# Second convolution of all four graphs in 512-column products, and the last graph's residual formed like the others'

**Profile.** How to read it: one execution, slowest core, us unless ns; L and a number is a source line. 1 busy time by engine, 2 the same in 40 slices (tenths; PEclk the granted TensorE clock), 3 DMA queues, 4 the chain that set the end, 5 groups by cost and what they waited for, 6 DMA issues and landing times.

```text
span 73.1 us, 1642 instructions; the slowest of 8 cores (72.3 to 73.1 us)
## 1 busy us (share of the span) xinstructions
PE 64.9 (89%) x468; PEld 60.3 (82%) x468; DVE 58.6 (80%) x217; ACT 45.1 (62%) x130; POOL 17.2 (23%) x58
## 2 busy tenths in 40 slices
PE   1996498999989999999999999999999999889800
PEld 1994287999879999999999999999999889658600
DVE  0163779989999999959294999897989899999950
ACT  0600399535889948256508353269839899999920
POOL 5995100192730000000000600401122643300000
PEclk9999999999999999999999999999999999999999
DMA  0998999898100000000000000000000000000223
GB/s 7 260 157 268 287 333 317 283 336 266 50 4 0 0 0 4 0 9 0 0 0 0 0 0 9 0 0 0 0 0 4 0 0 9 0 0 0 88 85 114
DMA packets 2888, 5.29 MB, mean 72 GB/s; under 512 B 320, under 2 KB 1728, under 8 KB 2880
## 3 DMA queue, kind: packets, MB, share of 16 engines
q1 hardware_dynamic: 2592, 4.99, 23.2%
q10 hardware_dynamic: 288, 0.20, 0.9%
HBM read 4.66 MB, written 0.52 MB: 71 GB/s over the span
## 4 chain that ended last, share of the span: by engine, by line
PE 68%; DVE 10%; DMA 7%; issue 5%; ACT 3%; POOL 1%; ACTq 1%; DVEq 1%; POOLq 0%
PE bank L1097 24%; DMA smalls<-small_dram 7%; PE bank L1041 6%; PE bank L1039 6%; PE bank L1040 6%; PE bank L1237 5%; PE bank L1090 5%; PE bank L1233 2%; PE bank L1082 2%; POOL rstd L384 1%; PE bank L1050 1%; PE bank L1056 1%; DVE msg L303 1%; DVE xn L868 1%; DVE edge L849 1%
## 5 line engine op out<-in xcount | busy, mean ns | idle before, releaser
L389 POOL TENSOR_TENSOR var<-mv,eps 128x2 f32<-128x2 f32 x4 | 0.9, 218 | 27.2 <-DVE mv L816 27.2
L1045 PE MATMUL bank<-ident 128*128 128x128 f32 x26 | 4.8, 367 | 1.5 <-POOL ident L423 1.5
L1045 PEld LDWEIGHTS bank<-ident 128*128 128x128 f32 x26 | 4.6, 279 | 1.5 <-POOL ident L423 1.5
L1258 PE MATMUL bank<-r_t,raw 128*128 128x128 f32 x32 | 5.3, 292 | 0.3 <-ACT raw L218 0.3
L1097 PE MATMUL bank<-cv_hi,c_wl 128*128 128x256 f32 x34 | 5.4, 289 | 0.0
L1097 PE MATMUL bank<-cv_hi,c_wh 128*128 128x256 f32 x34 | 5.3, 285 | 0.0
L395 POOL TENSOR_TENSOR imag<-mag,half 128x2 f32<-128x2 f32 x4 | 3.1, 775 | 8.9 <-ACT adjT L530 8.9
L1097 PE MATMUL bank<-cv_lo,c_wh 128*128 128x256 f32 x34 | 5.1, 288 | 0.0
L1258 PEld LDWEIGHTS bank<-r_t,raw 128*128 128x128 f32 x32 | 4.1, 190 | 1.1 <-ACT raw L218 0.9
L221 ACT ACTIVATE hT<-bank 128x256 f32<-128x256 f32 x4 | 1.5, 385 | 5.6 <-PE bank L1050 5.5
L1097 PEld LDWEIGHTS bank<-cv_hi,c_wl 128*128 128x128 f32 x34 | 4.6, 189 | 0.1
(11 more groups left out here) (180 smaller groups left out, 230.5 us busy)
## 6 DMA issues: line engine op xcount, KB each, us to landing
adjT<-adj_t_dram SPq DMA_DIRECT2D x2, 512.0 KB, 9.2
adj_in<-adj_dram SPq DMA_DIRECT2D x2, 512.0 KB, 11.9
raw<-w_taps_dram SPq DMA_DIRECT2D x3, 256.0 KB, 6.6
g_w<-w_gates_dram SPq DMA_DIRECT2D x1, 576.0 KB, 9.9
out_dram<-msg SPq DMA_DIRECT2D x4, 128.0 KB, 2.0
x_in<-x_dram SPq DMA_DIRECT2D x3, 128.0 KB, 6.8
raw<-w_taps_dram SPq DMA_DIRECT2D x1, 320.0 KB, 6.0
mids<-mid_dram SPq DMA_DIRECT2D x1, 196.0 KB, 4.6
```

The source lines that it names most:

```text
L1045: pe.matmul(bank[:, n, 0:P], ident[:, :], ident[:, :], start=True, stop=True)
L1258: last = pe.matmul(bank[:, BANK_PV[NT * b + t], 0:D], probT[b][:, m, t * P:(t + 1) * P], h2b[b][:, m, :], start=(m == 0), stop=(m == NT - 1))
```

**Old kernel.**

| | before |
|---|---|
| time, median of 3 | 74.87 us (74.78 to 76.64) |
| span of the profiled execution, slowest core | 73.1 us (its own time is not listed apart from the three above) |
| TensorE products / weight loads busy | 64.9 us (89%) / 60.3 us (82%) |
| VectorE busy | 58.6 us (80%) |
| ScalarE busy | 45.1 us (62%) |
| GpSimd busy | 17.2 us (23%) |
| granted TensorE clock, dies 0 and 1 | 1.000 and 0.992 |
| DMA | 5.29 MB, nearly all in the first 21 us |
| chain of waits, by engine | TensorE 68%, VectorE 10%, DMA 7%, issue 5% |

**Computes.**

```python
h = relu(ln(x))
c = relu(bn1(conv1d(h.T, conv1_w)))               # 1 tap
c = relu(bn2(conv1d(c, conv2_w, pad=8)) + h.T)    # 17 taps, 128 -> 128 channels
s = h @ w_se.T + b_se                             # 3 columns
A = exp(-dist2(s, s)) * adj
n = A @ relu(h @ w_msg.T + b_msg)
gi, gh = [c.T, n] @ w_ih.T + b_ih, h @ w_hh.T + b_hh
r, z = sigmoid(gi_r + gh_r), sigmoid(gi_z + gh_z)
x = x + (1 - z) * tanh(gi_n + r * gh_n) + z * h   # first residual
h2 = relu(ln(x))
S = (h2 @ W_a) @ (h2 @ W_a).T                     # scores
S = leaky(S / (norm * norm.T), -0.2)
x = x + elu(softmax(where(adj > 0, S, -9e15)) @ h2 + bias)
```

**Change tried.**

- The second convolution works on all four graphs at once: 78 products of 512 columns, with the common, odd and even sums in a PSUM bank each. It starts behind the first convolution of all four graphs and ends ahead of the first gate.
- x of graphs 2 and 3 is loaded by one DMA on the ScalarE queue, third there; before, two DMAs stood on the SyncE queue behind the taps. GpSimd forms their layer norm's power in one instruction.
- The power for the batch-norm constants is an instruction of its own (`norm_power`); before, it was part of graph 1's.
- `LATE` is empty: graph 3's residual is formed by `residual1`, `stats2`, `aggregates2`, `xn2_`, `gruT_` and `h2T_` as the other graphs' is.
- `hn` has a PSUM bank of its own (`BANK_HN`), banks and the order of all engines are new, and helpers are split into steps (`embedding`, `norm_consts`, `split_bias`, `moments1`). There is one warm-up product less.

```diff
-LATE = (3,)
+LATE = ()
-X_PARTS = (1, 1, 1, 1)
+X_GROUPS = ((0,), (1,), (2, 3))
-        common, hb = two("common", [P, G, H]), two("hb", [P, G, N])
-        cv_hi, cv_lo = (two(n, [P, 3, G, REACH + H + REACH], f32r) for n in ("cv_hi", "cv_lo"))
+        common, hb = sb("common", [P, B_CORE, H]), each("hb", [P, N])
+        cv_hi, cv_lo = (sb(n, [P, 3, B_CORE, REACH + H + REACH], f32r) for n in ("cv_hi", "cv_lo"))
...
-            load_x(2)
-            load_x(3)
...
+            def norm_power():
+                pool.wait_ge(bn_step, 1)
+                pool.wait_ge(half_made, 1)
+                pool.tensor_tensor(bn_r[:, :], bn_v[:, :], half[:, 0, :], ALU.pow).then_inc(bn_step, 1)
...
-            act.dma_start(x_in[1][:, :, :], x[1]).then_inc(x_loaded[1], 16)
+            act.dma_start(x_in[1], x1_in).then_inc(x_loaded[1], 16)
             act.dma_start(smalls[:, :], small).then_inc(small_loaded, 16)
+            act.dma_start(x_all[:, 2:4, :, :], x23).then_inc(x_loaded[2], 16)
...
-            def conv2_common(k, part, term):
-                pe.wait_ge(c1_hi_done, G * (k + 1))
+            def conv2_common(part, term, first=False, last=False):
+                pe.wait_ge(sums_split[part], SUMS_LO if term == LH else SUMS_HI)
+                pe.wait_ge(c1_hi_done, B_CORE)
                 pe.wait_ge(pads_made, 1)
-                pe.wait_ge(sums_split[part], SUMS_LO if term == LH else SUMS_HI)
                 if term == HL:
-                    pe.wait_ge(c1_lo_done[k], 1)
-                last = terms(ps_cols(BANK_COMMON[k]), c2_sh, c2_sl, cv_hi[k][:, 0], cv_lo[k][:, 0], term,
...
+                    for k in range(PAIRS):
+                        pe.wait_ge(c1_lo_done[k], 1)
+                mm = terms(ps(BANK_COMMON), c2_sh, c2_sl, cv_hi[:, 0], cv_lo[:, 0], term,
+                           [(m, m) for m in range(*SUM_PARTS[part])], first, last)
...
             pe.wait_ge(ident_made, 1)
-            warm(13, 0)
+            warm(12, 0)
             hT_(0)
-            pe.wait_ge(hT_done[0], 1)
+            conv1(0)
             hT_(1)
-            conv1(0)
+            messages(0)
             conv1(1)
-            messages(0)
+            hT_(2)
+            hT_(3)
+            pe.wait_ge(c1_done, 1)
             messages(1)
-            conv2_common(0, 0, HH)
...
+            conv1(2)
+            pe.wait_ge(c1_done, 2)
+            conv1(3)
+            messages(2)
+            messages(3)
+            pe.wait_ge(c1_done, 3)
+            conv2_common(2, HH, first=True)
...
+            conv2_even(1, LH, last=True)
+            conv2_odd(0, HL)
+            conv2_odd(1, LH, last=True)
+            pe.wait_ge(n_lo_done, 1)
+            gate_z_h(0)
...
-            centered_base(3)
-            x1_base(3)
...
-            x1_share(3)
...
-            x1_keep(3)
-            centered_share(3)
...
-            centered_keep(3)
...
-            row_scale(3)
...
+            gruT_(3)
...
+            h2T_(3)
```

More of the change, by code:

```diff
@@ L42, with build @@
 W_MSG, W_A, W_BIAS, NMID = 0, SE_EVEN, SE_EVEN + D, 2 * SE_EVEN + D
[L45 to L59, removed]
+BANK_HT = (0, 1, 3, 4)
+BANK_CONV1 = (0, 1, 3, 1)
+BANK_MSG = (2, 0, 4, 5)
+BANK_SIDES = (6, 5)
+BANK_DIST = (6, 6, 5, 4)
+BANK_NMP = (2, 1, 4, 6)
+BANK_COMMON = 3
+BANK_CONV2 = 0
+BANK_HN = (0, 4, 5, 4)
+BANK_R = (6, 7, 2, 6)
+BANK_ZI = (2, 3, 7, 5)
+BANK_GRU = (4, 4, 2, 6)
+BANK_H2T = (2, 6, 4, 5)
+BANK_XP = (7, 6, 4, 5)
+BANK_SCORE = (7, 5, 2, 7, 4, 7, 5, 4)
+BANK_IMAG = (5, 6, 6, 3)
 BANK_RROW = (0, 0, 0, 0)
-BANK_PROB = (4, 7, 5, 1, 3, 1, 0, 5)
-BANK_PV = (7, 3, 5, 4, 3, 1, 0, 5)
-def build(nc, x, adj, adj_t, small, mid, att_in, w_taps0, w_taps1, w_taps2, w_taps3, w_gates, out):
+BANK_PROB = (2, 7, 3, 2, 6, 7, 3, 1)
+BANK_PV = (2, 7, 1, 2, 6, 7, 3, 1)
+def build(nc, x0, x1_in, x23, adj, adj_t, small, mid, att_in, w_taps0, w_taps1, w_taps2, w_taps3, w_gates, out):
     fp32 = mybir.dt.float32
@@ L243, in d_hi, with hb_sum, n_rounded @@
             eng.wait_ge(pads_made, 1)
-            rounded(eng, cv_hi[k][:, 1:3, :, REACH:REACH + H + 1], c1_diff[k][:, :, :, :]).then_inc(d_split[k], 1)
+            rounded(eng, cv_hi[:, 1:3, pair(k), REACH:REACH + H + 1], c1_diff[:, :, pair(k), :]).then_inc(d_split[k], 1)
         def d_lo(eng, k):
             eng.wait_ge(d_split[k], D_HI)
-            eng.tensor_tensor(cv_lo[k][:, 1:3, :, REACH:REACH + H + 1], c1_diff[k][:, :, :, :],
-                              cv_hi[k][:, 1:3, :, REACH:REACH + H + 1].bitcast(fp32),
+            eng.tensor_tensor(cv_lo[:, 1:3, pair(k), REACH:REACH + H + 1], c1_diff[:, :, pair(k), :],
+                              cv_hi[:, 1:3, pair(k), REACH:REACH + H + 1].bitcast(fp32),
                               ALU.subtract).then_inc(d_split[k], 1)
[L252 to L257, removed]
+        def hb_sum(eng, b):
+            eng.wait_ge(common_done, 1)
+            eng.tensor_tensor(by_parity(hb[b][:, :]), by_parity(hT[b][:, :]),
+                              common[:, b, :].unsqueeze(2).broadcast_to([P, H, 2]), ALU.add).then_inc(hb_done, 1)
+        def n_rounded(eng, b):
+            eng.wait_ge(nmp_mm, b + 1)
+            rounded(eng, n_hi[b][:, :], ps_cols(BANK_NMP[b])).then_inc(n_hi_done[b], 1)
         def messages_out(eng, b):
@@ L369, in _, with rstd1_ @@
                 store(b)
-            for b in range(B_CORE):
-                sp.wait_ge(stored[b], 16)
+            sp.wait_ge(stored, 16 * B_CORE)
         @block.gpsimd
         def _(pool):
-            def rstd1_(b):
-                pool.wait_ge(mv1_done, b + 1)
+            def rstd1_(n):
+                of = slice(X_GROUPS[n][0], X_GROUPS[n][-1] + 1)
+                pool.wait_ge(mv1_done, X_GROUPS[n][-1] + 1)
                 pool.wait_ge(eps_made, 1)
-                pool.tensor_tensor(var1[b][:, 0:NT], mv1[b][:, :, 1], eps[:, :], ALU.add).then_inc(var1_done, 1)
-                pool.wait_ge(var1_done, b + 1)
+                pool.tensor_tensor(var1[:, of, :], mv1[:, of, :, 1], eps[:, of, :], ALU.add).then_inc(var1_done, 1)
+                pool.wait_ge(var1_done, n + 1)
@@ L414, in late_constants, with identity @@
                 last.then_inc(late_consts, 1)
-            def dist_pads(k):
-                for side in (dl[k], dr[k]):
+            def identity():
+                pool.memset(ident[:, :], 0.0).then_inc(ident_zero, 1)
+                pool.wait_ge(ident_zero, 1)
+                pool.affine_select(out=ident[:, :], in_=ident[:, :], compare_op=ALU.not_equal, fill=1.0,
+                                   base=0, pattern=[[-1, P]], channel_multiplier=1).then_inc(ident_made, 1)
+                pool.memset(eps[:, :, :], LN_EPS).then_inc(eps_made, 1)
+                pool.memset(half[:, :, :], -0.5).then_inc(half_made, 1)
@@ new lines, in conv_pads, with dist_constants @@
+            def conv_pads():
+                pool.memset(c1[:, :, 0:N + 2:N + 1], 0.0)
+                pool.memset(c1_diff[:, 1, :, H:H + 1], 0.0)
+                for padded in (cv_hi, cv_lo):
+                    pool.memset(padded[:, :, :, 0:REACH].bitcast(fp32), 0.0)
+                    last = pool.memset(padded[:, :, :, REACH + H:REACH + H + REACH].bitcast(fp32), 0.0)
+                last.then_inc(pads_made, 1)
+            def dist_constants():
+                for k in range(PAIRS):
+                    last = pool.memset(lr[k][:, :, :, :], 0.0)
+                last.then_inc(dist_zero, 1)
+                pool.wait_ge(dist_zero, 1)
+                for k in range(PAIRS):
+                    pool.memset(lr[k][:, :, 1, LR - 4:LR - 2], -0.5)
+                    last = pool.memset(lr[k][:, :, 0, LR - 2:LR], -0.5)
+                last.then_inc(dist_consts, 1)
@@ L418, in dist_pads @@
+            def dist_pads():
+                for side in (*dl, *dr):
                     last = pool.memset(side[:, :].bitcast(fp32), 0.0)
                 last.then_inc(dist_padded, 1)
[L421 to L443, removed]
+            identity()
@@ L595, in _ @@
-            candidate_tanh(0)
-            dist_operands(1)
-            exp_dist(2)
-            n_hi_(2)
-            update(1)
+            sums_rounded(act, 3)
+            gate_rounded(act, 0)
+            d_hi(act, 1)
+            messages_out(act, 1)
+            d_hi(act, 0)
+            h_rounded(act, 3)
+            gate_rounded(act, 2)
+            common_()
+            dist_operands(0)
+            h_rounded(act, 2)
+            exp_dist(0)
+            exp_dist(1)
+            c_rounded(act, 0)
@@ L600, in _ @@
+            update(0)
+            dist_operands(1)
+            messages_out(act, 2)
+            n_rounded(act, 1)
+            hn_(0)
+            reset(0)
+            exp_dist(2)
+            exp_dist(3)
+            candidate_tanh(0)
+            update(1)
+            hn_(1)
             reset(1)
+            n_rounded(act, 2)
+            candidate_tanh(1)
+            n_rounded(act, 3)
             hn_(2)
-            candidate_tanh(1)
-            common_(1)
```

(326 more changed lines are left out.)

503 lines of the change are left out of this document (162 added, 341 removed).

**Forecast.** TensorE was taken to bound 11.9 to 62.9 us and VectorE the end behind it. Savings of 4.4 us less losses of 2.0 us gave 2.4 us, from 74.87 to about 72.5 us, range 70.2 to 75.4 us.

**Outcome.** New time over old: 1.062, so slower.

| | before | after |
|---|---|---|
| time, median | 74.97 us (4 runs) | 79.47 us (79.14 to 79.96, 4 runs) |
| ratio, 95% interval | | 1.062 [1.058, 1.067] |
| span of the slowest core | 73.1 us | 77.4 us |
| TensorE products / VectorE busy | 64.9 / 58.6 us | 65.8 / 62.0 us |
| mean granted clock, dies 0 and 1 | 1.000, 0.992 | 0.971, 0.966 |

The kernel became 6% slower. The last two lines hold the case: on core 4, the slowest of both profiled executions, the second convolution starts 8.35 us later, all behind it is 4.1 us shorter, and the difference is the 4.3 us of the spans. (The first product is 0.9 us ahead of the 11.90 us at which the chain of the kernel before took the convolution up.)

A forecast was written before the change was run, and what follows sets the result against it.

The forecast's parts named there:

- will wait about 1 us more there: Ahead of the second convolution, which waits for all four graphs: TensorE, idle 1.35 us before, loses about 1 us more.
- The second convolution in 512-column products: TensorE's second convolution: 78 products at about 0.216 us replace 156 at 0.12 us, 16.8 against 18.7 us, at most 1.9 us less.
- The last graph's residual, formed like the others': TensorE-bound stretch: drops 2.9 us of product groups, adds two pairs of transposes of about 0.22 us, 2.5 us less.
- The 1 us charged for bunching: Gates follow the whole convolution, so VectorE and ScalarE have less in the middle and more at the end: 1 us lost.
- The rival named for the other side: At the end, four graphs' bunched VectorE work plus the last graph's longer chain outweigh TensorE's gain: 76.5 us; slower, chance 0.12.

**Why the prediction was wrong.**

The main cause of the loss: the second convolution of all four graphs can start only when x of graphs 2 and 3 is there and through its first layer norm, first convolution and split. That transfer of 256 KB, issued at 1.65 us, landed at 9.1 us on the slowest core. The first product of the convolution came at 19.37 us instead of 11.02 us, and everything behind it is a block of rigid length: 58.0 to 58.3 us on every core of the changed kernel and in the five runs that altered only its start, 62.1 us on the same core before. While it waited, TensorE was idle for 4.2 us between 7 and 14 us, and its granted clock fell to 0.50 until about 19 us. With the layer norm of graphs 2 and 3 taken from x that was there already (which makes their results wrong and only leaves the wait out), and GpSimd's memsets moved, the kernel took 73.65 us, ratio 0.977 [0.971, 0.983] to before, against 79.47 us and 1.062.

Point by point:

- The forecast was 72.5 us with 2.4 us gained; measured were 79.47 us. The step that failed is that TensorE "will wait about 1 us more there", ahead of the second convolution. The 8.35 us of later start hold 2.44 us of work that only moved ahead of it (transposes, first convolution and messages of graphs 2 and 3: 0.44 + 0.86 + 1.14 us, by the rows of the run in which nothing waited for their x), and nearly 6 us of loss: 2.9 us more idle time (4.2 against 1.35 us), the rest mostly work at half the clock. The estimate asked how long TensorE idles in the old schedule, and not when the last input lands in the new one. The transfer stands in the diff, third in ScalarE's queue, and a single x of 128 KB on the late part of the other queue already took up to 7.0 us before, on core 4. The fall of the clock had no term at all.
- The 5.8 us between 79.47 and 73.65 us have two parts. Waiting for the transfer, together with the clock that the wait costs, is 4.9 us (78.58 against 73.65 us). GpSimd's memsets, which the change had moved beside VectorE's layer norm, are 0.9 us (79.47 against 78.58 us), or 1.4 us by the ratios. The clock by itself, measured with the memsets left where the change had them, is 1.6 us, or 2.2 us by the ratios: with 17 more warm-up products in the waits the kernel took 77.85 us. That the order of VectorE, and not the arrival, held up the start is ruled out: with the memsets moved and graph 1's work ahead of the statistics of graphs 2 and 3 the time was 78.34 us, ratio 1.046, against 78.58 us and 1.044 with the memsets moved alone.
- The second convolution in 512-column products was to save up to 1.9 us, at 0.216 us each. They take 0.236 us (15 in 3.54 us), 18.4 us for 78 against 18.7 us for 156: the term was 0.3 us. The pace was read from records of 128x256 float32 products, another kind; both widths of the float32r products pass at 0.46 to 0.47 ns a column, although there are half as many weight loads for the same columns. So these loads had not limited the pace before.
- The last graph's residual, formed like the others', was to take 2.5 us from TensorE. Put alone into the kernel before, with an order of my own around it, it made it 1.5 us slower (76.78 us, ratio 1.020 [1.014, 1.025]). The 18 records dropped as the sum has it, but TensorE's busy time fell by only 1.0 us on core 5 (65.9 to 64.9 us); why not by more was not looked into. From 54 to 62.9 us TensorE was now idle for 2.5 us, since graph 3's layer norm on VectorE stood ahead of it, and its work moved behind that, where it lengthened the end. A full TensorE does not bound a stretch if what is taken out of it was there to shorten another engine's chain. What this part costs in the order of the whole change stays open.
- The 1 us charged for bunching, the gates of every graph following the whole convolution, was not isolated. Behind the convolution's start the changed kernel is 4.1 us shorter; 2.44 us of that is moved work, so 1.7 us is the true gain of all the rest together, out of the 2.8 us that the products at their measured pace (0.3 us) and the residual as forecast (2.5 us) would have given TensorE. That leaves room for about 1 us, argued and not shown.
- The rival named for the other side, bunched work on VectorE and the last graph's longer chain, gave 76.5 us. It is not the cause of this loss: with only the start altered, and all of the bunched work left as it was, the kernel took 73.65 us. Its second half is real in the old order, though, as the 1.5 us of the residual alone show.

Why the transfer takes 7.45 us was not tried out. In the trace the DMA engines are at 0.94 to 1.05 of their share from 7 to 12 us while the taps of the second convolution, queued from the other engine from 1.62 us on, travel too. The Trainium skill, "DMA: Bandwidth & Descriptors", section "Issuing engines are not separate DMA queues", says that DMAs of the scalar and sync engines interleave on the same 16 engines; the trace agrees, in that x of graphs 2 and 3, issued from ScalarE at 1.65 us, landed at 9.1 us among the taps: the first two of those, issued from SyncE at 1.62 and 2.09 us, landed at 8.9 and 9.5 us.

**What to carry to other kernels.**

Before work is joined over all inputs, write down when the last input lands, on the slowest core, and add the chain from there to the first joined product; the idle time of the old schedule says nothing about it. A long stretch at a constant length behind one event (here 58 us on eight cores and in six runs) shows that, for what follows, only the event's time matters. A cut on the busiest engine counts only if the other engines' chain ends earlier too, so follow the last graph, not the sum. And idle time in a fixed stretch is not work saved: look for the same work further back.

**What the runs showed of the hardware.**

- The granted clock fell to 0.50 on TensorE after a stretch in which it worked for 0.70 of 3.0 us and then for 1.04 of 2.0 us, and dummy products in the waits kept it at 1.00, which gained 1.6 us in a kernel of 79 us. Placed in front of work that was ready, they held that work up by up to 1 us in another run.
- Four VectorE layer-norm instructions of 128x128 took 2.48 us while GpSimd ran four memsets of 128x512, and 1.12 us alone. The Trainium skill, "GPSIMD Engine Reference", section "Specifications", has GpSimd share its SBUF interfaces with VectorE, in contention with VectorE's instructions in a two-port mode or with two SBUF inputs. The trace agrees that the two hinder each other: one of the four took 1.91 us, where the usual length is 0.34 us. Which mode it ran in, no run here shows.
- A float32r product of 512 columns passes at 0.236 us at clock 1.00. The Trainium skill, "TensorE: Matmul & The Clock Gate", section "Wait — 56ns, not 53.3ns?", has N / 2.4 GHz + about 2.5 ns for back-to-back products, 215.7 ns at 512 columns. The measurement for these float32r products decides: 9% more.
- The same transfer landed at 8.4 us on one core and 10.5 us on another of one execution, and on both the convolution began 8.1 us later (16.41 and 18.59 us).
